# A first stage with evictions a turn later, exchanges on GpSimd's queue and four transpose banks

## The edit

It acts in the first stage alone. VectorE evicts the projections of turn k-3 in its turn k instead of those of k-2; the four rotations inside the loop come in turns 10, 11, 14 and 15 instead of two in turn 9 and two in turn 13. The exchanges of groups 0 to 5 are issued by GpSimd with semaphores of their own, not by SyncE. The weights of pair 0 are asked for once the third and the fifth tile of x have landed; of the constants, cols comes first, then mats, and identf six tiles later, each with a semaphore of its own. The transposes have four PSUM banks instead of two, and the small product ps_b uses a bank of ps_y. The last items of TensorE are ordered K7, V14, N5, V15.

```diff
@@ -164,6 +164,8 @@
 
 
         c_cols = sem("c_cols")
+        c_mats = sem("c_mats")
+        c_id = sem("c_id")
         c_rope = sem("c_rope")
 
         x_ld = sems("x_ld", NX)
@@ -180,6 +182,7 @@
         wv_ld = sems("wv_ld", 2)
         raw_done = sem("raw_done")
         sw_ld = sems("sw_ld", 2)
+        sw1_ld = sems("sw1_ld", 2)
         rope_done = sem("rope_done")
         sqq_done = sem("sqq_done")
         sqg_done = sem("sqg_done")
@@ -333,9 +336,10 @@
                 if r >= 2:
                     sy.wait_ge(rope_done, r - 1)
                 c0 = (r % 2) * 1024
+                landed = sw1_ld[r % 2] if r < 6 else sw_ld[r % 2]
                 for (a, b) in ((0, 32), (32, 0), (64, 96), (96, 64)):
                     sy.dma_start(swb[a:a + 32, c0:c0 + 1024],
-                                 raw[b:b + 32, c0:c0 + 1024]).then_inc(sw_ld[r % 2], 16)
+                                 raw[b:b + 32, c0:c0 + 1024]).then_inc(landed, 16)
 
             def rope_dst(p, kind, g):
                 if kind == "K":
@@ -346,7 +350,10 @@
 
             def rope_a(v, p, kind, g, r):
                 c0 = (r % 2) * 1024
-                v.wait_ge(sw_ld[r % 2], 64 * (r // 2 + 1))
+                if r < 6:
+                    v.wait_ge(sw1_ld[r % 2], 64 * (r // 2 + 1))
+                else:
+                    v.wait_ge(sw_ld[r % 2], 64 * (r // 2 - 2))
                 v.tensor_tensor(swb[:, c0:c0 + 1024], swb[:, c0:c0 + 1024],
                                 ropS[:, g * 1024:g * 1024 + 1024], ALU.mult)
                 v.tensor_tensor(rope_dst(p, kind, g), raw[:, c0:c0 + 1024],
@@ -432,14 +439,14 @@
                 lnv = sb(e1, "lnv", [128, 32], F32)
                 rs = sb(e1, "rs", [128, 32], F32)
                 b1s = sb(e1, "b1s", [128, 4], F32)
-                ps_t = e1.enter_context(nc.psum_tensor("ps_t", [128, 1024], F32))
+                ps_t = e1.enter_context(nc.psum_tensor("ps_t", [128, 2048], F32))
                 ps_y = e1.enter_context(nc.psum_tensor("ps_y", [128, 1024], F32))
-                ps_b = e1.enter_context(nc.psum_tensor("ps_b", [128, 512], F32))
+                ps_b = ps_y[:, 512:1024]
                 b1 = e1.enter_context(nc.Block())
                 onesf = sqb[:, 0:256].bitcast(F32)
 
                 def tbank(g):
-                    return ps_t[:, (g % 2) * 512:(g % 2) * 512 + 512].bitcast(BF16)
+                    return ps_t[:, (g % 4) * 512:(g % 4) * 512 + 512].bitcast(BF16)
 
                 def ybank(u):
 
@@ -456,37 +463,38 @@
                 def p1_sy(sy):
                     for g in range(32):
                         if g == 2:
-                            sy.dma_start(mats[:], mats_in).then_inc(c_cols, 16)
-                            sy.dma_start(identf[:], identf_in).then_inc(c_cols, 16)
                             sy.dma_start(cols[:], cols_in).then_inc(c_cols, 16)
-                        if g == 12:
+                            sy.dma_start(mats[:], mats_in).then_inc(c_mats, 16)
+                        if g == NX:
+                            sy.dma_start(identf[:], identf_in).then_inc(c_id, 16)
+                        if g == 14:
                             sy.dma_start(ropC, ropeC).then_inc(c_rope, 16)
                             sy.dma_start(ropS, ropeS).then_inc(c_rope, 16)
                         if g >= NX:
                             sy.wait_ge(x_nrm, g - NX + 1)
                         sy.dma_start(xt[:, (g % NX) * 1024:(g % NX) * 1024 + 1024],
                                      x_in[g * 128:(g + 1) * 128, :]).then_inc(x_ld[g % NX], 16)
-
-                        for r in {24: (0, 1), 31: (2, 3)}.get(g, ()):
-                            swap_dma(sy, r)
-                    swap_dma(sy, 4)
-                    swap_dma(sy, 5)
                     sy.wait_ge(c_rope, 32)
-                    sy.wait_ge(c_cols, 48)
+                    sy.wait_ge(c_id, 16)
 
                 def p1_gp(g_):
+                    g_.wait_ge(x_ld[2], 16)
                     g_.dma_start(wqk[:, 0:2048], wqk_in[0]).then_inc(wqk_ld[0], 16)
+                    g_.wait_ge(x_ld[4], 16)
                     g_.dma_start(wvb[:, 0:2048], wv_in[0]).then_inc(wv_ld[0], 16)
-                    for r in range(5):
-
-                        g_.wait_ge(raw_done, r + 1)
+                    for r in range(6):
+
+                        swap_dma(g_, r)
+                        if r == 5:
+                            continue
                         if r >= 2:
                             g_.wait_ge(nm_done, r - 1)
                         c0 = (r % 2) * 1024
                         g_.tensor_tensor(sqb[:, c0:c0 + 1024], raw[:, c0:c0 + 1024],
                                          raw[:, c0:c0 + 1024], ALU.mult).then_inc(sqg_done, 1)
-                    g_.dma_start(wqk[:, 2048:4096], wqk_in[1]).then_inc(wqk_ld[1], 16)
-                    g_.dma_start(wvb[:, 2048:4096], wv_in[1]).then_inc(wv_ld[1], 16)
+                        if r == 4:
+                            g_.dma_start(wqk[:, 2048:4096], wqk_in[1]).then_inc(wqk_ld[1], 16)
+                            g_.dma_start(wvb[:, 2048:4096], wv_in[1]).then_inc(wv_ld[1], 16)
                     g_.wait_ge(wqk_ld[1], 16)
                     g_.wait_ge(wv_ld[1], 16)
 
@@ -511,7 +519,7 @@
                     AFTER[second] += [("V", 2 * tb + 1)] + ([("Q", tb)] if tb < 4 else [])
                 for k, r in ((8, 0), (9, 1), (12, 2), (13, 3), (16, 4)):
                     AFTER[k] += [("N", r)]
-                AFTER[17] = [("K", 7), ("V", 14), ("V", 15), ("N", 5)]
+                AFTER[17] = [("K", 7), ("V", 14), ("N", 5), ("V", 15)]
                 order = []
                 for k in range(18):
                     for item in AFTER[k]:
@@ -519,14 +527,14 @@
                 assert len(order) == NFIRST - 2
 
                 def p1_pe(t):
-                    t.wait_ge(c_cols, 48)
+                    t.wait_ge(c_mats, 16)
                     u = 0
                     for k in range(18):
                         if k < 16:
                             for g in (2 * k, 2 * k + 1):
                                 t.wait_ge(x_nrm, g + 1)
-                                if g >= 2:
-                                    t.wait_ge(x_t, g - 1)
+                                if g >= 4:
+                                    t.wait_ge(x_t, g - 3)
                                 for c in range(NCH):
                                     ins = t.transpose(
                                         tbank(g)[:, c * 128:(c + 1) * 128],
@@ -535,12 +543,15 @@
                                 ins.then_inc(x_tp, 1)
                         if k == 1:
                             t.wait_ge(b1_mm, 1)
+                            t.wait_ge(c_cols, 16)
                             t.matmul(ps_b[:, 0:24], onesf, cols[:, 72:96],
                                      start=True, stop=True).then_inc(b1_mm, 1)
                         for (kind, arg) in AFTER[k]:
                             if u == 0:
                                 t.wait_ge(wqk_ld[0], 16)
                                 t.wait_ge(wv_ld[0], 16)
+                            if u == 3:
+                                t.wait_ge(b1_mm, 3)
                             if u >= 4:
                                 t.wait_ge(aux_free, u - 3)
                             if kind == "N":
@@ -556,6 +567,7 @@
                                     proj_mm(t, whole, 0, kind, arg, m, ybank(u))
                             u += 1
                     t.wait_ge(mx_done, 1)
+                    t.wait_ge(c_id, 16)
                     t.wait_ge(aux_free, u)
                     bound_t(t, u)
                     u += 1
@@ -566,7 +578,7 @@
                     assert u == NFIRST
 
                 def p1_act(s):
-                    s.wait_ge(c_cols, 48)
+                    s.wait_ge(c_cols, 16)
                     for k in range(18):
                         if k < 16:
                             s.wait_ge(x_mv, k + 1)
@@ -648,36 +660,36 @@
                             v.wait_ge(b1_mm, 2)
                             v.tensor_reduce(b1s[:, 0:3], ps_b[:, 0:24].rearrange(
                                 "p (b o) -> p b o", b=3), AX.X, ALU.add)
-                            v.drain()
+                            v.drain().then_inc(b1_mm, 1)
                             for b in range(3):
                                 v.tensor_scalar(out=cols[:, 72 + 8 * b:80 + 8 * b],
                                                 in0=cols[:, 72 + 8 * b:80 + 8 * b],
                                                 scalar1=b1s[:, b:b + 1], scalar2=None,
                                                 op0=ALU.subtract)
-                        if k == 9:
+                        if k == 10:
                             v.wait_ge(c_rope, 32)
                             rope("K", 0, 0)
+                        if k == 11:
                             rope("Q", 0, 1)
-                        if k == 13:
```

(20 more changed lines are left out.)

## The computation

```python
# x: (4, 4096, 1024) float32, 16 heads of 64
x = x + attention(layernorm(x))     # rotary embedding on q and k, softmax over all 4096 keys
x = x + ffn(layernorm(x))           # three blocks of two 1024x1024 layers with 4-bit weights and LoRA
def attention(x):
    q = rope(x @ Wq.T + bq); k = rope(x @ Wk.T + bk); v = x @ Wv.T + bv
    return softmax(q @ k.T / 8) @ v @ Wo.T + bo
```

## The kernel as it stood

| what | before |
|---|---|
| time, median of 3 runs | 1717.54 us (1715.61 to 1940.51) |
| profiled execution: time, span of the slowest core | 1716.78 us, 1715.2 us |
| granted TensorE clock, by core | 0.982 to 0.985 |
| busy share of the span: TensorE, ScalarE, VectorE, GpSimd | 92%, 83%, 52%, 10% |
| last instruction of the first stage (bias of the scores, ScalarE) | starts at 156.53 us |
| transposes and projections, first start on TensorE | 23.26 us, 44.75 us |

### Its profile

One profiled execution on the slowest core, in us unless ns is written; L12 is line 12 of the kernel. 1 busy time (PEld: TensorE's weight loads), 2 busy tenths in 40 slices (PEclk: granted clock), 3 DMA queues, 4 the chain that ended last, 5 costly groups with the idle time before them and its releaser, 6 DMA issues.

```text
span 1715.2 us, 46269 instructions; the slowest of 8 cores (1702.3 to 1715.2 us)
## 1 busy us (share of the span) xinstructions
PE 1582.1 (92%) x18007; PEld 620.9 (36%) x18007; DVE 890.0 (52%) x1446; ACT 1420.8 (83%) x1457; POOL 173.4 (10%) x216
## 2 busy tenths in 40 slices
PE   1757999999999999999999999887998999999998
PEld 1534234224323323423432432222334445445444
DVE  4563664664466575466566545423348443343353
ACT  4555999999999999999999999998995685685670
POOL 0002000000000000000000010008001102003200
PEclk9878999999999999999999999999999999999999
DMA  9534432432532333253243253055227528329923
GB/s 252 158 87 74 94 80 46 105 74 54 109 85 67 70 89 83 52 111 73 50 103 82 54 104 84 17 160 198 72 72 194 102 67 144 85 66 190 220 65 148
DMA packets 76243, 173.38 MB, mean 101 GB/s; under 512 B 9600, under 2 KB 29440, under 8 KB 75008
## 3 DMA queue, kind: packets, MB, share of 16 engines
q1 hardware_dynamic: 50112, 115.11, 21.0%
q0 software_dynamic: 25920, 55.32, 20.0%
HBM read 146.54 MB, written 33.03 MB: 105 GB/s over the span
## 4 chain that ended last, share of the span: by engine, by line
PE 76%; ACT 4%; DVE 4%; DVEq 2%; issue 2%; DMA 2%; ACTq 0%; SPq 0%
PE ps_m L1048 16%; PE ps_m L1031 16%; PE ps_x L288 16%; PE ps_m L917 10%; PE ps_m L886 9%; PE ps_m L1059 5%; ACT pp L1203 4%; PE ps_m L900 1%; PE ps_x L791 1%; DMA x2scr<-XT 1%; PE ps_x L283 1%; DVE wsum L1335 1%; DVEq L1317 1%; DMA swb<-raw 1%; DVEq L1304 1%
## 5 line engine op out<-in xcount | busy, mean ns | idle before, releaser
L1203 ACT ACTIVATE pp<-ps_m,biasM 128x1024 bf16<-128x1024 f32 x1024 | 1092.8, 1121 | 35.2 <-PE ps_m L1034 31.7
L1031 PE MATMUL ps_m<-qb,kb 64*128 64x512 bf16 x1024 | 395.0, 386 | 22.6 <-ACT pp L1203 16.7
L1048 PE MATMUL ps_m<-pp,vb 128*32 128x512 bf16 x4096 | 398.4, 390 | 5.7 <-DVE oraw L1235 5.6
L1034 PE MATMUL ps_m<-qb,kb 64*128 64x512 bf16 x1024 | 397.0, 388 | 0.0
L1031 PEld LDWEIGHTS ps_m<-qb,kb 64*128 64x128 bf16 x1024 | 94.6, 92 | 394.3 <-issue 394.2
L288 PE MATMUL ps_x<-XT,wqk 128*32 128x512 bf16 x2688 | 216.2, 382 | 7.0 <-DVE raw L323 7.0
L1059 PE MATMUL ps_m<-pp,mats 128*32 128x512 bf16 x2048 | 199.9, 379 | 1.2 <-issue 1.2
L1048 PEld LDWEIGHTS ps_m<-pp,vb 128*32 128x32 bf16 x4096 | 100.1, 93 | 224.0 <-issue 223.9
L917 PE MATMUL ps_m<-prep,vb 128*128 128x512 bf16 x768 | 173.9, 384 | 0.2
L323 DVE TENSOR_SCALAR raw<-ps_x,cols 128x512 bf16<-128x512 f32 x89 | 66.7, 750 | 164.9 <-PE ps_x L288 150.9
L1524 POOL DMA_DIRECT2D prep<-qwT_in x96 | 50.9, 531 | 820.9 <-DVE prep L1305 813.9
(11 more groups left out here) (145 smaller groups left out, 1718.3 us busy)
## 6 DMA issues: line engine op xcount, KB each, us to landing
prep<-sT_in SPq DMA_DIRECT2D x96, 256.0 KB
XT<-rows_in POOLq DMA_DIRECT2D x48, 512.0 KB, 8.3
xt<-x_in SPq DMA_DIRECT2D x32, 512.0 KB, 5.6
swb<-raw SPq DMA_DIRECT2D x192, 64.0 KB, 2.4
prep<-qwT_in POOLq DMA_DIRECT2D x96, 128.0 KB, 4.3
w_bf<-wout SPq DMA_DIRECT2D x48, 256.0 KB, 4.3
XT<-x_in SPq DMA_DIRECT2D x16, 512.0 KB, 6.3
x2scr<-XT SPq DMA_DIRECT2D x16, 512.0 KB, 3.1
```

The lines of the kernel that those rows point to most:

```text
L1031: t.matmul(ps_s[:, o0:o0 + 512], kb[0:64, k0:k0 + 128], qb_[0:64, q0:q0 + 512], start=True, stop=True, tile_position=(0, 0))
L1034: t.matmul(ps_s[:, o0 + 512:o0 + 1024], kb[64:128, k0:k0 + 128], qb_[64:128, q0:q0 + 512], start=True, stop=True, tile_position=(64, 0)).t ...
L1048: t.matmul(ps_o[32 * i:32 * i + 32, :], vb[:, v0 + 32 * i:v0 + 32 * i + 32], pp[:, h0:h0 + 512], start=(kt == 0), stop=(kt == 31), tile_po ...
L1203: s.activation(pp[:, (j % NPB) * 1024:(j % NPB) * 1024 + 1024], ps_s[:, (j % 2) * 1024:(j % 2) * 1024 + 1024], AF.Exp, bias=biasM[:, p % 2 ...
```

## Forecast, written ahead of the run

The prediction took a program-order loop through VectorE's evictions to bind the first stage; 8 (start) + 12 (exchanges) + 11 (projections) = 31 us sooner, later stages otherwise unchanged, giving 1687 us, range 1676 to 1705.

## On the chip

Run time went down by 2.4%.

The changed kernel takes 1676.92 us (median of 5 runs, 1674.78 to 1894.39; before, in the same comparison, 1719.61 us). The ratio is 0.9762, with a 95% interval of 0.9747 to 0.9777, about 41 us. Runs disturbed by a lower clock on one die reach 1894 and 1940 us and are left out of the ratio. The profiled execution took 1674.78 us with a span of 1673.2 us on its slowest core, which is now core 0; it was core 1 before.

What follows compares the result with a forecast made beforehand.

Steps and rivals of the forecast that it cites:

- What bound the stage: First stage, until 156.7 us: no engine is full; a program-order loop through VectorE's evictions, statistics, normalisation, transposes and projections binds.
- The start, 8 us: Start of the first stage: with weights and constants put back, x tiles and cols come about 8 us sooner.
- The rotation exchanges, 12 us: VectorE waits 14.8 us for exchanges; a queue of their own and ropes one per turn should remove 12.
- The projections, 11 us of 18: VectorE's waits for projections into raw, 14.0 and 9.3 us: 4.95 stays in the tail, 11 of the other 18 gained.
- not counted twice: First-stage transposes, 67.0 us idle ahead: mostly the loop's idle time, so four transpose banks get no separate gain.
- The way to the other side: GpSimd's queue delivers exchanges and pair 1's weights late, held projection banks stall TensorE; 1722 us; chance of slower 0.03.

## Afterwards

### Why the prediction was right, and which of its steps was mis-sized

The prediction was 1687 us, in a range of 1676 to 1705; the kernel takes 1676.9 us, 1 us inside the range's lower edge. The direction and what bound the stage were right, the size was 10 us short: the stage ended 38.5 us sooner where 31 were counted, and the rest lies within the scatter of the slowest core. The likeliest outcome by the prediction's chances was a change within 2% (0.60); the measured 2.4% had 0.37.

**What bound the stage.** The prediction said that no engine was full and that a loop through engines in program order bound the stage: VectorE evicts a projection, waits for TensorE to finish it, and only then does the statistics on which the next normalisation, transposes and projection depend. The runs bear this out, and it is the main cause of the measured outcome: evicting one turn later, with the rotations (ropes) a turn later and one per turn, and nothing else changed, ended the stage 30.7 us sooner, against 38.5 us for the whole change, and took 0.9804 of the time of before (0.9766 to 0.9842). Spreading the ropes alone gave 4.0 us. VectorE's waits for projections fell from 30.6 to 10.3 us by that part alone, to 5.8 in the whole change.

**A term left out, the clock.** The prediction counted nothing for TensorE's clock. Over the stage the granted clock rose from 0.89 to 0.98, and the same 628 matmuls took 75.6 us instead of 81.9. This followed no edit of its own, so the clock added at most some 6.2 us to what the waits for projections gave.

**The start, 8 us.** The prediction had VectorE's wait for x tiles and ScalarE's for constants end 8 us sooner. It came out at 8.8 us at the beginning of turn 3 on the profiled cores, of which 1.8 us are a shorter wait for a small product (6.3 to 4.5 us) that four transpose banks alone give too. Delaying weights and constants alone ended the stage 7.6 us sooner, so the loop behind it keeps the gain.

**The rotation exchanges, 12 us.** Before the change VectorE waited 14.8 us for rows that DMAs exchange. All of it went, so the size was nearly right, but neither of the remedies named did it alone. The prediction gave the gain to a queue of their own together with ropes one per turn. The queue alone took the wait to 3.6 us and gained 5.0 us in all; the ropes alone left it at 13.3 us. The later evictions with later, spread ropes took it to 3.2 us on SyncE's old queue: there SyncE sent the first exchanges 2.1 us before VectorE asked for them, and 2.3 us after in the kernel before, as it first had to wait for the buffer of an x tile. In the changed kernel, going back to SyncE's queue cost 1.9 us of stage. The Trainium skill (DMA: Bandwidth & Descriptors, section "Issuing engines are not separate DMA queues") says that starting DMAs from several engines saves only the time a sequencer takes to initiate them. The traces agree on the transfers: a 64 KB exchange lands in 2.6 us after issue from GpSimd and in 3.2 us from SyncE (medians). But in the kernel before more than issue time could be saved: SyncE takes 4.9 us to issue two groups, and the queue alone took 11.2 us off VectorE's wait. SyncE had sent the first two groups only from 73.4 us, behind the x tile, though the first group's data was there at about 62 us.

**The projections, 11 us of 18: this is the step that was mis-sized.** It read VectorE's waits for the K and Q projections (23.3 us), left out those for V (7.3 us more), set 4.95 us of the tail aside as fixed, and took more than a third of the rest as turned into other waits. Measured, 24.8 us of the 30.6 went. The tail's wait for the last K fell too, from 4.95 to 2.69 us, and to 3.4 us with the later evictions alone, where TensorE's last items stood in their old order. What did come back was 6.6 us for x tiles, which the faster loop reaches sooner, one of them 4.4 us behind 2 MB of rope tables in the same queue, and 3.3 us of VectorE's shift, a small instruction that is stretched beside GpSimd's multiply: 15 us net, where 11 were counted. Waits on ScalarE and on the four projection banks, which the prediction named as the takers, were small: ScalarE waited 1.7 us for the shifts' results (3.3 before), and TensorE 5.6 us for evictions (3.9 before), 3.0 us at most in one piece.

**The transpose banks, "not counted twice".** The prediction took the transposes' 67 us of idle time as mostly the loop's and counted nothing for four banks instead of two. Half right. Four banks alone in the kernel before end the stage 11.8 us sooner, so that idle time was not only the loop's. In the changed kernel, going back to two banks costs 3.6 us of stage and nothing in the whole that can be measured; that the extra turn absorbs the later transposes fits this, and no run shows it by itself.

**The way to the other side.** The prediction's way to no gain was GpSimd's queue delivering late and TensorE stalled by held banks. It did not happen: no wait of VectorE for an exchange is left. The queue had another cost. GpSimd spends 2.0 us on issuing an exchange ahead of its multiply, and the multiply then runs beside VectorE's shift, a 128x2 instruction of 0.14 us that three times took 0.85 to 1.46 us.

The parts don't add: alone they give 30.7, 11.8, 7.6 and 5.0 us, 55 together, for 38.5 us. Extra turn, banks and queue are in part remedies for the same waits. Behind the stage the kernel gained nothing (1551.5 us before, 1553.5 after, medians of eight cores); the few microseconds by which the slowest core's span gained more than the stage are its scatter, and no cause is claimed for them. Also not run were the extra turn without the spread ropes and the new order of the last items of TensorE.

### What to carry to other kernels

Where every engine is half busy, look for a loop through engines that work in program order, and add up all waits of the engine that closes it, over every tile that it serves; taking one consumer a turn further from its producer, with the ropes spread, was worth 30.7 us of a 156.5 us stage here, without a faster VectorE instruction. Measure remedies alone and also by taking them out of the finished kernel: four banks were worth 11.8 us alone and 3.6 us there. When a DMA or any other work is put ahead of an instruction on a shared engine, check what that instruction now runs beside.

### What the runs showed of the hardware

VectorE's shift, an instruction on two small SBUF tensors (128x2, 0.14 us), took 2.00 us while a GpSimd multiply of 1.91 us on SBUF ran, and ended 0.02 us after it, in the kernel in which only the exchanges had moved to GpSimd. In the changed kernel the same happened at 55.92 us (0.85 us), 61.18 us (1.40 us) and 85.85 us (1.46 us), each beside a multiply. The statistics at 60.30 us, which read one SBUF tensor, ran beside the multiply shown here in their usual 0.68 us. The lost time shows as a long instruction, not as idle time, so no view of waits lists it. GpSimd's and VectorE's timelines of the changed kernel:

```profile
60.64 1.90 POOL L493 TENSOR_TENSOR sqb<-raw 128x1024 bf16<-128x1024 bf16 x1
```

```profile
61.18 1.40 DVE L622 SCALAR_TENSOR_TENSOR nb<-mv,rs 128x2 f32<-128x2 f32 x1
```

In the kernel before, and in the changed kernel with the exchanges back on SyncE, all sixteen shifts took 0.14 to 0.16 us; there the multiplies start without the 2.0 us of issuing ahead of them. The Trainium skill (SBUF — State Buffer, section "SBUF: two separate sides") states that VectorE and GpSimd share one pair of ports as an exclusive lock held for a whole instruction, and counts VectorE instructions with two SBUF inputs among those that are blocked by a GpSimd operation that reads SBUF. The trace agrees in this: the shift has two SBUF inputs and lasts until the multiply ends. By the same section of the Trainium skill the ports go to whichever starts first; the 2.00 us shift is recorded as starting 0.07 us ahead of its multiply and still ended with it, so there the trace doesn't settle which came first.

TensorE's granted clock was 0.84 between turn 3 and the last statistics before and 0.98 after. In the kernel before TensorE stood idle for 10.18 us up to 126.78 us. The granted clock was 0.50, the 1.2 GHz level, in the 1.72 us behind that, and eight matmuls of a projection from 128.50 us took 3.23 us (granted clock 0.58 over them); from 131.73 us on it was 1.00, the 2.4 GHz level, and the next eight of the same kind, from 140.28 us, took 1.89 us. TensorE's timeline of the kernel before:

```profile
126.78 1.92 PE L531 MATMUL ps_t<-mats,xn 128*128 128x128 bf16 x16 [10.18 <-ACT XT L590]
128.50 3.23 PE L283 MATMUL ps_y<-XT,wqk 128*128 128x512 bf16 x8
...
140.28 1.89 PE L283 MATMUL ps_y<-XT,wqk 128*128 128x512 bf16 x8
```
